# Integer-count aggregation with late bias seeds, and a second normalisation from accumulated sums, in a two-layer graph kernel

## The edit

In the second layer the matrix scaled by rsqrt(deg) is no longer built: TensorE aggregates with the integer counts `m_t`, which are exact in one part, and the factor is put in elsewhere (the hidden tiles then carry sqrt(deg), with b1 seeded times sqrt(deg), and the second projection is scaled by 1/deg). Hidden biases and the last bias are written into PSUM by VectorE and ScalarE ahead of the matmuls, not added by ScalarE's relu or by one-row matmuls. The first bias is seeded into `bq` and not into x @ W, whose products then begin before the edge counts are done, in another order. The degrees come from one product with a full block of ones. The second layernorm takes its mean from row sums accumulated in the add, and its variance from ScalarE's squares. At the end ScalarE's reciprocal square root takes the place of a square root and a reciprocal, the scaling of the groups is shared among ScalarE and VectorE group by group, and the stores are issued from two queues. The groups of one-hots begin with two groups of 2 instead of 4, and the counts of filler matmuls differ (14 to 13; 8 and 6 to 16 and 8).

```diff
-            act.wait_ge(bias0_in, 16)
-            act.wait_ge(std_done, 1)
-            for t in range(NT):
-                nc.scalar.activation(ps_q[t][:], bias0, ACT.Copy, scale=std[:, t:t + 1]).then_inc(q_seeded, 1)
-
             def q_hi(t):
+                act.wait_ge(rstd_done, 1)
...
-            split_hi(1, DT - 1)
+            q_hi(0)
             for t in range(NT):
                 act.wait_ge(b_ps_done, t + 1)
                 nc.scalar.activation(b_hi[:, t, :], ps_b[t][:, 0:N], ACT.Copy).then_inc(b_hi_done, 1)
-            q_hi(0)
-            act.wait_ge(deg_ps_done, NT)
-            nc.scalar.activation(deg[:], ps[3][:, 0:2 * NT].rearrange("p (t k) -> p t k", k=2)[:, :, 0],
-                                 ACT.Copy).then_inc(deg_done, NT)
+            split_hi(1, DT - 1)
+            act.wait_ge(bias0_in, 16)
+            act.wait_ge(r_wt_done, 1)
+            act.wait_ge(m_t_done, NT)
+            act.wait_ge(bq_written, 1)
+            for t in range(NT):
+                nc.scalar.activation(ps_bq[t][:], bias0, ACT.Copy, scale=r_wt[:, t:t + 1]).then_inc(bq_seeded, 1)
             q_hi(1)
             for c in range(2):
                 split_hi(2, c)
-            act.wait_ge(dinv_done, 1)
-            for t in range(NT):
-                nc.scalar.activation(dinv_eye[:, t, :], ident, ACT.Copy,
-                                     scale=dinv[:, t:t + 1]).then_inc(dinv_eye_done, 1)
+            act.wait_ge(deg_root_done, 1)
+            for t in range(NT):
+                nc.scalar.activation(root_eye[:, t, :], ident, ACT.Copy,
+                                     scale=deg_root[:, t:t + 1]).then_inc(root_eye_done, 1)
             for c in range(2, DT):
                 split_hi(2, c)
...
-            act.wait_ge(m_scaled_done, NT)
-            nc.scalar.activation(m_hi[:], ps_m, ACT.Copy).then_inc(m_hi_done, 1)
-            split_hi(3, 0)
-
-            act.wait_ge(deg_root_ps_done, 1)
-            nc.scalar.activation(root_row[:], ps_deg_root, ACT.Copy).then_inc(root_row_done, 1)
+            act.wait_ge(root_ps_done, 1)
+            nc.scalar.activation(root_bc[:], ps_root, ACT.Copy).then_inc(root_bc_done, 1)
             act.wait_ge(bias1_ps_done, 1)
             nc.scalar.activation(bias1[:], ps_bias1, ACT.Copy).then_inc(bias1_done, 1)
-            split_hi(3, 1)
+            for t in range(NT):
+                act.wait_ge(minus_mean2_done, t + 1)
+                nc.scalar.activation(temp[:, t, :], x_sb[:, t, :], ACT.Square, bias=minus_mean2[:, t:t + 1],
+                                     accum_out=square_total2[:, t:t + 1]).then_inc(x1_squared, 1)
             for t in range(NT):
                 act.wait_ge(scale2_done, t + 1)
                 act.wait_ge(x1_positive_done, t + 1)
                 nc.scalar.activation(node_hi[:, t, :], ps_bq[t][:], ACT.Copy,
                                      scale=scale2[:, t:t + 1]).then_inc(h1_hi_done, 1)
+            act.wait_ge(q_lo_done, NT)
+            act.wait_ge(root_bc_done, 1)
+            act.wait_ge(bias1_done, 1)
+            for j in range(2):
+                nc.scalar.activation(ps_z[j][:, 0:N], root_bc[:], ACT.Copy,
+                                     scale=bias1[:, j:j + 1]).then_inc(z_first_seeded, 1)
+            for c in range(2):
+                split_hi(3, c)
             for c in range(2, DT):
                 split_hi(3, c)
             for c in range(DT):
...
             for j in range(HT):
 
                 act.wait_ge(z_ps_done, j + 1)
-                if j == 0:
-
-                    act.wait_ge(bias1_done, 1)
-                nc.scalar.activation(ps_z[j % ZR][:, 0:N], ps_z[j % ZR][:, 0:N], ACT.Relu,
-                                     bias=bias1[:, j:j + 1]).then_inc(z_relu_done, 1)
                 if j >= ZR:
 
                     act.wait_ge(z_used, j - ZR + 1)
-                act.wait_ge(z_relu_done, j + 1)
-                nc.scalar.activation(z_hi[:, j % ZR, :], ps_z[j % ZR][:, 0:N], ACT.Copy).then_inc(z_hi_done, 1)
+                nc.scalar.activation(z_hi[:, j % ZR, :], ps_z[j % ZR][:, 0:N], ACT.Relu).then_inc(z_hi_done, 1)
...
+                if j in (11, 12):
+                    if j == 11:
+                        act.wait_ge(deg_root_done, 1)
+                        act.wait_ge(bias2_in, 16)
+                        act.wait_ge(h1_lo_done, 2 * NT)
+                    k = j - 11
+                    for t in range(NT):
+                        nc.scalar.activation(ps_out[k][:, t * HALF:(t + 1) * HALF], bias2[:, halves[k]], ACT.Copy,
+                                             scale=deg_root[:, t:t + 1]).then_inc(out_seeded, 1)
...
+            act.wait_ge(factor_done[0], 1)
+            for t in range(NT):
+                for g in range(NG // 2):
+                    cols = slice(g * GROUP, (g + 1) * GROUP)
+                    nc.scalar.activation(temp[:, t, cols], ps_out[0][:, t * HALF + g * GROUP:t * HALF + (g + 1) * GROUP],
+                                         ACT.Copy, scale=factor[:, 0, t, g:g + 1]).then_inc(scaled_done, 1)
+            for k in (1, 0):
+                act.wait_ge(part_done[k][1], NG // 2 if k else ADDS)
+                act.dma_start(out_rows[1][:, halves[k]], work[:, 1, halves[k]]).then_inc(stored, 16)
...
+            dve.wait_ge(deg_ps_done, 1)
+            for t in range(NT):
+                nc.vector.scalar_tensor_tensor(out=work[:, 0, t * P:(t + 1) * P], in0=ps_deg[:, t * P:(t + 1) * P],
+                                               scalar=1.0, in1=ident, op0=ALU.mult, op1=ALU.mult,
+                                               accum_out=deg[:, t:t + 1]).then_inc(deg_done, 1)
             q_lo(1)
-            for t in range(NT):
-                dve.wait_ge(dinv_ps_done, 1)
-                nc.vector.tensor_tensor(ps_m[:, t, :], ps_dinv, m_t[:, t, :].bitcast(F32),
-                                        ALU.mult).then_inc(m_scaled_done, 1)
-            dve.wait_ge(m_hi_done, 1)
-            dve.wait_ge(m_scaled_done, NT)
-            nc.vector.tensor_tensor(m_lo[:], ps_m, m_hi[:].bitcast(F32), ALU.subtract).then_inc(m_lo_done, 1)
+            dve.wait_ge(deg_done, NT)
+            nc.vector.reciprocal(inv_deg[:], deg[:]).then_inc(inv_deg_done, 1)
+
+            dve.wait_ge(deg_done, NT)
+            nc.vector.tensor_scalar(deg_mean[:], deg[:], 1.0 / D, None, ALU.mult).then_inc(deg_mean_done, 1)
 
             def x1_sum(t):
                 dve.wait_ge(relu_done, t + 1)
-                return mine(nc.vector.tensor_tensor(x_sb[:, t, :], ps_bq[t][:], x_sb[:, t, :], ALU.add))
-
-            def x1_stats(t, n_sum):
+                return mine(nc.vector.scalar_tensor_tensor(out=x_sb[:, t, :], in0=ps_bq[t][:], scalar=1.0,
+                                                           in1=x_sb[:, t, :], op0=ALU.mult, op1=ALU.add,
+                                                           accum_out=x1_total[:, t:t + 1]))
+
+            def x1_minus_mean(t, n_sum):
                 dve.wait_ge(dve_own, n_sum)
-                return mine(nc.vector.bn_stats(stats2[:, t, :], x_sb[:, t, :]))
-
-            def x1_moments(t, n_stats):
-                dve.wait_ge(dve_own, n_stats)
-                return mine(nc.vector.bn_aggr(mean_var2[:, t, :], stats2[:, t, :]))
-
-            def x1_var(t, n_moments):
-                dve.wait_ge(dve_own, n_moments)
-                nc.vector.tensor_scalar(var_deg2[:, t:t + 1], mean_var2[:, t, 1:2], EPS, deg[:, t:t + 1],
-                                        ALU.add, ALU.mult).then_inc(var2_done, 1)
+                nc.vector.tensor_scalar(minus_mean2[:, t:t + 1], x1_total[:, t:t + 1], -1.0 / D, None,
+                                        ALU.mult).then_inc(minus_mean2_done, 1)
 
             def x1_positive(t):
-                nc.vector.tensor_scalar(ps_bq[t][:], x_sb[:, t, :], mean_var2[:, t, 0:1], 0.0,
-                                        ALU.subtract, ALU.max).then_inc(x1_positive_done, 1)
+                dve.wait_ge(minus_mean2_done, t + 1)
...
+            def z_seed(j):
+                nc.vector.tensor_scalar(ps_z[j % ZR][:, 0:N], root_bc[:], bias1[:, j:j + 1], None,
+                                        ALU.mult).then_inc(z_seeded, 1)
...
-                nc.vector.tensor_tensor(z_lo[:, j % ZR, :], ps_z[j % ZR][:, 0:N], z_hi[:, j % ZR, :].bitcast(F32),
-                                        ALU.subtract).then_inc(z_lo_done, 1)
+                nc.vector.scalar_tensor_tensor(out=z_lo[:, j % ZR, :], in0=ps_z[j % ZR][:, 0:N], scalar=0.0,
+                                               in1=z_hi[:, j % ZR, :].bitcast(F32), op0=ALU.max,
+                                               op1=ALU.subtract).then_inc(z_lo_done, 1)
+                if j + ZR < HT:
+                    dve.wait_ge(z_lo_done, j + 1)
+                    z_seed(j + ZR)
...
+            q_part(0, 0, 1)
...
-            q_part(0, 0, 2)
+            q_part(0, 1, 3)
...
-            q_part(0, 2, 3)
+            q_part(0, 3, LAST)
```

(139 more changed lines are left out.)

101 lines of the change are left out of this document (36 added, 65 removed).

## The computation

```python
h = maximum(layernorm(x), 0)                       # x 256x512
adj = (0/1 adjacency, symmetric) + eye; adj = adj / maximum(adj.sum(1), 1)
h0 = h @ W + b
x = x + relu(dw[0]*h0 + dw[1]*adj@h0 + dw[2]*adj@adj@h0 + dw[3]*adj@adj@adj@h0)

h = maximum(layernorm(x), 0)
# edges counted with multiplicity, plus one more loop per node: M is a matrix of small integers
deg = M.sum(1); norm = rsqrt(deg)[src] * rsqrt(deg)[dst]
z = relu((norm-weighted sum of h over edges) @ W1 + b1)     # W1 512x2048
z = (norm-weighted sum of z over edges) @ W2 + b2           # W2 2048x512
z = z / maximum(l2 norm of each group of 64 columns, 1e-12)
return x + z
```

## The kernel as it stood

| what | value |
|---|---|
| median of three runs | 96.83 us |
| the profiled execution's own time | 96.37 us |
| its span | 94.3 us |
| PE busy | 81.9 us (87%) |
| PEld (weight load) busy | 69.9 us |
| ACT busy | 52.2 us |
| POOL busy | 48.3 us |
| DVE busy | 41.6 us |
| mean granted TensorE clock | 0.976 of full |
| share of the chain that ended last, PE | 64% |

### Profiler output for the unedited kernel

One profiled execution on the slowest core, in us unless ns is written; L12 is line 12 of the kernel. 1 busy time (PEld: TensorE's weight loads), 2 busy tenths in 40 slices (PEclk: granted clock), 3 DMA queues, 4 the chain that ended last, 5 costly groups with the idle time before them and its releaser, 6 DMA issues.

```text
span 94.3 us, 1570 instructions
## 1 busy us (share of the span) xinstructions
PE 81.9 (87%) x557; PEld 69.9 (74%) x557; DVE 41.6 (44%) x97; ACT 52.2 (55%) x116; POOL 48.3 (51%) x51
## 2 busy tenths in 40 slices
PE   5999978999997876999999999999999999996000
PEld 3787964565574665899999999999999999896000
DVE  5899965884034999503111111011111011146980
ACT  3399678853299327799866775562333212356200
POOL 5000760599073019999999999999900000000140
PEclk9999999999999999999999999999999999999955
DMA  2699805990079800093828400000000000000015
GB/s 24 129 361 403 316 6 143 375 371 11 0 165 393 335 0 3 25 353 97 315 110 248 192 7 0 0 0 0 0 7 0 0 0 0 0 0 0 0 56 167
DMA packets 6232, 10.88 MB, mean 115 GB/s; under 512 B 705, under 2 KB 1233, under 8 KB 6226
## 3 DMA queue, kind: packets, MB, share of 16 engines
q1 hardware_dynamic: 5938, 10.78, 33.2%
q10 hardware_dynamic: 288, 0.02, 0.2%
HBM read 10.27 MB, written 0.52 MB: 114 GB/s over the span
## 4 chain that ended last, share of the span: by engine, by line
PE 64%; DMA 10%; DVE 10%; ACT 8%; SPq 2%; issue 2%; DVEq 0%
PE bank L725 59%; DMA raw<-in_L_gnn_W 10%; ACT wt_hi L355 4%; PE bank L804 3%; PE bank L936 2%; DVE temp L703 2%; DVE stats L608 1%; DVE bank L620 1%; DVE x_sb L604 1%; ACT bank L440 1%; SPq L270 1%; DVE poly_lo L600 1%; ACT node_hi L394 1%; ACT temp L488 1%; ACT work L433 1%
## 5 line engine op out<-in xcount | busy, mean ns | idle before, releaser
L311 POOL TENSOR_TENSOR wt_lo<-raw,wt_hi 128x512 fp32r<-128x512 f32 x32 | 40.1, 1294 | 7.1 <-DVE poly_lo L558 4.2
L651 DVE TENSOR_TENSOR z_lo<-bank,z_hi 128x256 fp32r<-128x256 f32 x16 | 6.8, 425 | 34.9 <-ACT z_hi L475 34.9
L355 ACT ACTIVATE wt_hi<-raw 128x512 fp32r<-128x512 f32 x32 | 18.3, 626 | 1.5 <-DMA raw<-in_L_gnn_W 1.5
L469 ACT ACTIVATE bank<-bank,bias 128x256 f32<-128x256 f32 x16 | 7.2, 447 | 17.1 <-PE bank L725 17.1
L725 PE MATMUL bank<-feat_hi,wt_hi 128*128 128x256 f32 x64 | 16.1, 284 | 0.2 <-ACT feat_hi L460 0.2
L725 PE MATMUL bank<-feat_hi,wt_lo 128*128 128x256 f32 x64 | 16.0, 283 | 0.0
L725 PE MATMUL bank<-wt_hi,z_lo 128*128 128x256 f32 (+1 forms) x48 | 15.4, 320 | 0.0
L725 PE MATMUL bank<-wt_hi,z_hi 128*128 128x256 f32 (+1 forms) x48 | 15.3, 319 | 0.0
L725 PE MATMUL bank<-wt_lo,z_hi 128*128 128x256 f32 (+1 forms) x48 | 15.2, 317 | 0.0
L725 PEld LDWEIGHTS bank<-feat_hi,wt_hi 128*128 128x128 f32 x64 | 12.2, 191 | 0.4 <-issue 0.4
L725 PEld LDWEIGHTS bank<-feat_hi,wt_lo 128*128 128x128 f32 x64 | 12.3, 192 | 0.0
(11 more groups left out here) (126 smaller groups left out, 111.4 us busy)
## 6 DMA issues: line engine op xcount, KB each, us to landing
raw<-in_L_gnn_W SPq DMA_DIRECT2D x9, 1024.0 KB, 6.3
x_sb<-in_x SPq DMA_DIRECT2D x2, 256.0 KB, 3.9
out<-work SPq DMA_DIRECT2D x4, 128.0 KB, 1.8
z_sb<-in_L_gnn_b SPq DMA_DIRECT2D x1, 256.0 KB, 5.0
edge_i<-in_dst ACTq DMA_DIRECT2D x1, 17.0 KB, 1.7
edge_i<-in_src SPq DMA_DIRECT2D x1, 17.0 KB, 1.8
dw_sb<-_L_gnn_diffusion_weights ACTq DMA_DIRECT2D x1, 2.0 KB, 3.8
bias_rows<-in_L_gnn_b SPq DMA_DIRECT2D x1, 8.0 KB, 7.4
```

The lines of the kernel that those rows point to most:

```text
L311: nc.gpsimd.tensor_tensor(wt_lo[:, slot[u], c, :], raw[:, u % RAW, c, :], wt_hi[:, slot[u], c, :].bitcast(F32), ALU.subtract).then_inc(lo_ ...
L355: nc.scalar.activation(wt_hi[:, slot[u], c, :], raw[:, u % RAW, c, :], ACT.Copy).then_inc(hi_done[u], 1)
L469: nc.scalar.activation(ps_z[j % ZR][:, 0:N], ps_z[j % ZR][:, 0:N], ACT.Relu, bias=bias1[:, j:j + 1]).then_inc(z_relu_done, 1)
L651: nc.vector.tensor_tensor(z_lo[:, j % ZR, :], ps_z[j % ZR][:, 0:N], z_hi[:, j % ZR, :].bitcast(F32), ALU.subtract).then_inc(z_lo_done, 1)
```

## Forecast, written ahead of the run

TensorE's unbroken 45.77 us of hidden tiles and projections was taken to bound the kernel; gains of 1.3 + 0.2 + 1.2 + 0.5 = 3.2 us from an earlier start and shorter tail gave 93.6 us, 92.2 to 95.3 in 8 cases of 10.

## Timing with the edit

Faster: a run takes 4.1% less time than it did.

The changed kernel takes 92.78 us (median of four executions, 92.51 to 94.26), against 96.85 us for the kernel before beside it. The ratio is 0.959, 95% interval 0.952 to 0.966: faster by about 4 us. The profiled execution took 92.64 us with a span of 90.7 us; before, 96.37 us with 94.3 us, at a mean granted clock of 0.976 in both. The ratio and the times of the experiments leave out executions in which the granted TensorE clock fell and the time rose by over 1.5% (one of four here, at 94.26 us, one with the first product put back, three with the statistics back on VectorE, two with the whole old product order, one with one store queue), and where such an execution is the profiled one, as for the last two of these kernels, its trace is read outside the long stretch only (it took 47.3 us there).

The account below looks back on a forecast made before the run.

Parts of the forecast that it names:

- The stretch stays as long as it was, bound by TensorE: Hidden tiles and projections: TensorE's 45.77 us bound the kernel, matmuls unchanged; bank seeds of some 0.35 us run behind projections.
- the feared slower kernel: Hidden loop: TensorE waits for the bank seed in 13 later tiles, 4.6 us back, 98.2 us; slower by over 2%: 0.04.
- One product of x @ W in TensorE's wait of 0.90 us ahead of the transposes of the counts: Ahead of the edge counts' transposes: one of eight partial products fills TensorE's 0.90 us idle; part of about 1.3 us earlier.
- The degree product: Ahead of the relu of `bq`: 0.90 us of tiny matmuls shrinks to two wide ones, some 0.4 us less.
- Smaller first groups of one-hots: First groups of one-hots, ahead of the relu of `bq`: smaller groups may give 0.2 us more.
- The second layernorm and its aggregation: From the relu of `bq` to the hidden tiles: aggregation over 3 us earlier by VectorE alone, net gain 1.2 us.
- ScalarE's queue gives back about 2 us: Ahead of `feat_hi`: two squares, two bias seeds and four weight splits on ScalarE give back about 2 us.
- The tail: Behind the stretch: one reciprocal goes, small scalings cost about the same, stores spread over two queues: 0.5 us.

## Afterwards

### Why the prediction was right on the whole, and where its terms were off

Predicted were 93.6 us (92.2 to 95.3) from a gain of 3.2 us; measured were 92.78 us, from spans 3.6 us apart. The main cause of the measured outcome is that TensorE's unbroken stretch of hidden tiles and projections, 45.77 us before and 45.78 after, starts at 36.12 us and not at 38.83: 2.71 of the 3.6 us. Of these, 1.82 us come between the relu of `bq` and the stretch, where VectorE no longer builds the scaled matrix ahead of the add and shares the second layernorm's statistics with ScalarE; 0.89 us come ahead of the relu, most of it from one product of x @ W that fills a wait of TensorE. The tail behind the stretch gives the other 0.9.

- **The stretch stays as long as it was, bound by TensorE.** Right. The bank seeds, priced at 0.35 us, take VectorE 0.49 us each, and TensorE never waits for one. So the feared slower kernel, with such a wait in each of 13 tiles, did not come. ScalarE saved 7.2 us of relus in that loop, for nothing.
- **One product of x @ W in TensorE's wait of 0.90 us ahead of the transposes of the counts: 0.9 of the 1.3 us.** Right. With the old order put back whole, the rounding of the second row tile came 0.84 us later, counted from the transposes, and the kernel took 93.4 us against 92.64. With only the first product put back behind the transposes the rounding came just 0.41 us later: with three products ahead of the first polynomial round, TensorE's wait of 0.19 us ahead of that round was gone, and the round took 0.95 us and not 1.18.
- **The degree product: 0.4 us.** Over-sized. TensorE's piece with five products of x @ W and this one took 4.75 us with the four tiny matmuls and 4.54 us with the two wide ones: 0.21 us. The 0.90 us of the tiny ones in the timeline overlapped the product ahead of them.
- **Smaller first groups of one-hots: 0.2 us.** Wrong. The transposes of the counts start at 14.69 us and not at 14.57. They wait for ScalarE's copy of the counts, and that stands behind three weight splits which begin when the weights land (12.49 us before, 12.61 after). In all six traced kernels in which these splits begin at 12.49 us or later, the transposes start 2.08 or 2.09 us behind their beginning. So an earlier first comparison does not move them, and one comparison more was added. Ahead of the relu the gain is 0.89 us, where 1.3 + 0.2 were forecast.
- **The second layernorm and its aggregation: 1.2 us net.** The mechanism was right, the size too small: from the relu of `bq` to the stretch it takes 8.42 us and not 10.24, so 1.82 us. Two parts carry it. With the scaled matrix built again ahead of the add, the add started 1.64 us later and the stretch 1.29 us later (94.17 us). With the statistics back on VectorE the second row tile was positive 1.6 us later and the stretch started 1.23 us later (93.91 us, one execution). Both stretches came some 0.3 us less late than the step that was undone, as a wait of 0.4 us in the changed kernel, described in the last section, was then not there. Dropping the eight low-part products brought TensorE's end of the aggregate 0.45 us closer to the last rounding ahead of it (1.53 us and not 1.98); this is read from the timelines and was not run alone.
- **ScalarE's queue gives back about 2 us.** Right in kind, too large, and this is why the net was too small. TensorE finishes the aggregate 6.67 us after the relu starts, and 10.03 us before: 3.36 us earlier, as forecast ("over 3 us"). Of that 1.82 us reach the stretch, so the queue takes 1.5 us: TensorE now waits 1.75 us between the end of the aggregate and the stretch, and waited 0.21 us before. With the four splits moved behind the aggregate's rounding, the stretch started 1.60 us earlier and the kernel took 90.91 us, with no new wait in the stretch. That the queue is served in order shows in the rounding, which waits behind the splits although its data is ready at 34.37 us. By the Trainium skill, "TensorE: Matmul & The Clock Gate", section "Architectural detail: the array is 16× 32×32, not 1× 128×128", ScalarE is strictly first in, first out; the trace agrees.
- **The tail: 0.5 us.** Under-sized; it is 0.9 us. Counted from the start of the last product group, the factors are ready after 4.42 us and not 5.47: a reciprocal of 0.2 us is gone, and the wide scalings no longer stand between them on VectorE. The small scalings and the last add then take 1.99 us and not 1.45, more than the forecast allowed them, so the last add ends after 6.41 us and not 6.92: 0.5 us. The last store is issued after 6.96 us and not 7.94, another 0.5 us, which was not counted beside the first. With all four stores on one queue, in the order in which they are done, the tail was 8.98 us and not 8.8; so the second queue is worth about 0.2 us. That the rest comes from issuing the quarters as they are done, instead of row tile by row tile, is read from the traces and was not run alone.

That the total came within 0.8 us was partly luck: the terms that were too large (1.3 and 0.2 us ahead of the relu, measured together as 0.89) and those that were too small (1.2 and 0.5 us, measured 1.82 and 0.9) partly cancelled. One risk was passed over: another table function on ScalarE. Both traces have a single table load of 1.28 us, at 1.6 us of the span, off the path. The Trainium skill, "ScalarE: Activation LUTs", section "What ACT_TABLE_LOAD costs", gives about 1283 ns for the load itself; the trace agrees. The bias seeds and the counts of filler matmuls were not put back alone either; the granted clock is full from 27 us to the end of the stretch in the changed kernel.

### What to carry to other kernels

A factor that a matrix and a normalisation both could carry belongs where it costs no step on the path: the integer matrix needed no scaling, and the square root of the degree rode on a scale that was applied anyway. Then look at each engine's queue between the step that got faster and the one that bounds: work that is not needed yet, four weight splits here, stands in front of the one small copy that TensorE waits for, and moving it behind gave 1.6 us more. Note also that a step undone alone can show less than it is worth, as another wait may go with it. Work taken off engines that wait for TensorE, here 7.2 us of ScalarE's, gives nothing.

### What the runs showed of the hardware that was not expected

With the scaled matrix back, TensorE waited 2.34 us ahead of its filler matmuls, and the granted clock in that stage fell. Busy time by stretch, in that kernel (busy time and instructions of five engines, then the granted clock as a share of full speed, the DMA share and GB/s):

```profile
core 0: us, PE busy (x) PEld busy (x) DVE busy (x) ACT busy (x) POOL busy (x), PEclk, DMA share, GB/s
...
29.50:31.90 2.40, 0.11 (x2) 0.00 (x0) 2.24 (x9) 1.19 (x5) 0.00 (x0) 1.00 0.81 305
31.90:34.00 2.10, 2.05 (x10) 1.59 (x11) 2.00 (x5) 1.79 (x4) 1.79 (x3) 0.52 0.02 7
```

0.52 is close to the lower level (1.2 of 2.4 GHz). Eight filler matmuls took 1.88 us and not 1.05. It did not set the start of the stretch, since ScalarE's splits ended later than the aggregate (37.00 against 36.49 us). In the changed kernel TensorE waits 0.64 us there, and the clock stays full.

In the changed kernel ScalarE's second `node_hi` starts at 32.15 us, though the tile it reads is done at 31.72 and its scale at 31.70; the first one starts 0.1 us after the last of its inputs. The same 0.4 us stands in the kernels with the splits late, with either order of products and with one store queue, but not in those with the matrix or the statistics put back. It is why those two kernels' stretches start 0.3 us less late than the step that was undone. Nothing in the traces names its cause, and no run was made to find it.
